# A vision tower on one core: segments 0 and 1 ahead of the C products, the expert bias turn behind the scan, dt's bias in the row copy, split first taps

## The chip, the cores and the metric

One core of a Trainium2 chip runs the whole program in one launch. The metric is the device time of one execution in microseconds (us). Three runs of the kernel before took 129.21, 129.32 and 129.43 us; their median is 129.32 us.

## The reference

Eight images of 128x128 pixels give 512 tokens of width 192. Three stages follow, each added to the token:

```
h = layernorm(patches(x with its 4 shifts)) @ W + b            # token embedding, 512 x 192
u = layernorm(h)
z, xBC, dt = split(u @ W_in)                                   # 384 | 384+64+64 | 6 heads
dt  = softplus(dt + dt_bias)
xBC = silu(causal_conv_4_taps(xBC) + conv_b);  x, B, C = split(xBC)
y   = scan(x*dt, -exp(A_log)*dt, B, C) + D*x                   # sequences of 64, one chunk each
h  += rmsnorm(y * silu(z)) * norm_w @ W_out
h  += mixture of 9 experts(layernorm(h))                       # top-1 of 9, expert 0 always
```

Everything is float32. Of the layer's parts the change touches the second half's layer norm, the input projection, the dt path, the scan's segment sums, the gated norm and the place where the experts' first biases are transposed.

## The kernel before, in words

All five engines run lists of instructions that are written out by hand; an engine runs its list strictly in order and waits on counted semaphores. Nothing is planned at run time: what stands earlier in an engine's list runs earlier.

The 512 tokens are four tiles of 128; tiles 0 and 1 are half 0, tiles 2 and 3 half 1. The token embedding is computed on TensorE for half 0, then half 1 (L1146), with sums of squares in quarter-width column groups (`quad`, L1097). Each half then goes through two norms: `token_squares` (L1137) gives VectorE the variance of the embedding's norm, `centred` and `scaled` write h, `moments`, `variances` and `normalise` make u (L751); GpSimd takes the inverse roots (L451).

Around the change TensorE's list reads, in order: turn half 0 of u (L1196 in `turn`), `token_squares(1)`, six transposes that turn the experts' first biases (L1228, the bias turn), four projections of xBC for half 0 (`project_xbc(n, 0)`, L1209), `project_z(0, 0)` (L1217), turn half 1, `project_z(1, 0)`, the dt projection of all four tiles (L1243: eight matmuls in four column groups of 32, one group per tile), `project_xbc(0, 1)`, the transpose of dt's rows (L1249), three more xBC projections, and the rest of z. The projection of half 0 waits until ScalarE has copied the turned u out of PSUM (`keep_turned(0)`, L583).

ScalarE's list there: `keep_turned(0)`, the copy of the turned expert biases b1 (L603), three `last_tap` of half 0 (L610: tap times weight plus bias), `keep_turned(1)`, the copy of dt's rows (L633), `last_tap(0, 1)`, softplus as Abs, Exp, Ln (L636 to L638), `last_tap(1, 1)`, two more, the Silu of the convolution, the Silu of z, and the Exp of the segment sums (`decay`, L649).

VectorE adds the other three taps (`conv`, L833), adds dt's bias (L847), forms dt and A*dt (L851, L853), masks the C products (L860), multiplies (L868, L873), gates y by z (L886), adds the squares (L893), takes the gated variance (L902), and adds the mixed output to h (`mixed`, L920). GpSimd multiplies A*dt into the stairs (L483), the input of `segments`.

After the convolution TensorE's list reads: C products (L1315), `segments(0)`, `segments(1)` (L1264), turns of x (L1271), `segments(2)`, `segments(3)`, the scan (`skip_term`, `ssd`), then `y_sums(0)` (L1300), `out_projection(0)`, `out_projection(1)` (L1307), `y_sums(1)`, `out_projection(2)`, `out_projection(3)`, and the turn of the second layer norm's output. From there on it is the experts: hidden layer, gelu on ScalarE, down projection (L1395, L1399, L1408), with gathers and scatters of rows issued by GpSimd (L496, L504, L511).

Of the kernel before, what the change touches and what calls it, by code (L numbers as in the profile page):

```python
# [15 lines left out]
ALU = mybir.AluOpType  # L16
ACT = mybir.ActivationFunctionType
AX = mybir.AxisListType

P = 128  # L20
TOKENS, D = 512, 192
TILES = TOKENS // P
# [8 lines left out]
QW = P // QUADS  # L31
DH = D // 2
DI, DS, NH, HD = 384, 64, 6, 64
NC4 = (DI + 2 * DS) // P
TAPS = 4
# [55 lines left out]
def vit_tower(nc, xT_d, wtok_d, const_d, vec_d, win_d, wout_d, ws_d, b2_d, w1a_d, w1b_d, w2_d, rows_d, base_d, out_d):  # L91
    ctx = ExitStack()
    with ctx:
        def sb(name, shape, dt=FP32):
            return ctx.enter_context(nc.sbuf_tensor(name, shape, dt))

        def sem(name):
            return ctx.enter_context(nc.semaphore(name))
# [69 lines left out]
        minus_half = sb("minus_half", [P, TILES])  # L168
        rstd = sb("rstd", [P, TILES])
        table_out = sb("table_out", [P, 1])  # L170
        dtx = sb("dtx", [P, TILES, NH])
        dta = sb("dta", [P, TILES, NH])
        dt = sb("dt", [P, TILES, NH])
        adt = sb("adt", [P, TILES, NH])
# [99 lines left out]
        dt_turned = sem("dt_turned")  # L274
        z_ready = sem("z_ready")
        zs_ready = sem("zs_ready")
        dt_biased = sem("dt_biased")
        softplus_ready = sem("softplus_ready")
        a_ready = sem("a_ready")
        adt_ready = sem("adt_ready")  # L280
# [152 lines left out]
        def _(pool):  # L433
# [66 lines left out]
            def gather_base(j):  # L500

                if j >= 4:
                    pool.wait_ge(result_ready, TILES + j - 3)
                pool.indirect_dma_start(hb[:, j % 4], None, base_d,  # L504
                                        bass.IndirectOffsetOnAxis(ap=tok_u[:, j:j + 1], axis=0)
                                        ).then_inc(base_gathered[j % 4], 16)
# [13 lines left out]
            pool.wait_ge(base_stored, 16 * TILES)  # L520
            for j in range(4):
                gather_base(j)
            pool.wait_ge(out_stored, 16)
            pool.wait_ge(targets_ready, 1)
            for j in range(NR):
# [1 line left out]
                if j + 4 < NR:  # L527
                    gather_base(j + 4)
            pool.wait_ge(spare_targets_ready, 1)
            pool.wait_ge(overflow_known, 1)  # L530
            spare = pool.value_load(who_i[0:1, OVER:OVER + 1], min_val=0, max_val=OVER)
            for o in range(OVER):
                with pool.If(spare < OVER - o):
                    j = NR + o
# [8 lines left out]
        def _(act):  # L543
            done = [0]

            def link(ins):
                done[0] += 1
                ins.then_inc(act_done, 1)
                act.wait_ge(act_done, done[0])
# [49 lines left out]
            act.activation(ea[:], vec[:, V_ALOG:V_ALOG + NH], ACT.Exp).then_inc(a_ready, 1)  # L599
            keep_square_rows(1)  # L600
            keep_turned(0)
            act.wait_ge(b1_turned, 1)
            act.activation(b1[:], ps[:, 0, 0:NE * FC].rearrange("p (f e) -> p e f", e=NE), ACT.Copy).then_inc(b1_ready, 1)  # L603

            def last_tap(n, half):

# [23 lines left out]
                last_tap(n, 0)  # L630
            keep_turned(1)
            act.wait_ge(dt_projected, 1)
            act.activation(part[:, 0:P], ps[:, 4, 0:P], ACT.Copy).then_inc(dt_copied, 1)  # L633
            last_tap(0, 1)
            act.wait_ge(dt_biased, 1)
            link(act.activation(dta[:], dtx[:], ACT.Abs))  # L636
            link(act.activation(dta[:], dta[:], ACT.Exp, scale=-1.0))
            act.activation(dta[:], dta[:], ACT.Ln, bias=1.0).then_inc(softplus_ready, 1)  # L638
            last_tap(1, 1)
# [15 lines left out]
            def square_gated(half):  # L655

                for c in range(DC):
                    act.wait_ge(y_gated, half * DC + c + 1)
                    act.activation(sq[:, c, HALF[half]], acc[:, c, HALF[half]], ACT.Square).then_inc(y_squared, 1)

            square_gated(0)
            square_gated(1)
            fetch_table(ACT.Exp)

# [54 lines left out]
        def _(dve):  # L719
            done = [0]  # L720

            def link(ins):
                done[0] += 1
                ins.then_inc(dve_done, 1)
                dve.wait_ge(dve_done, done[0])
# [21 lines left out]
            def normalise(tiles, roots, normed):  # L747

                dve.wait_ge(rstd_ready, roots)
                for i in tiles:  # L750
                    dve.tensor_scalar(u[:, i], h[:, i, 0:D], bna[:, i, 0:1], rstd[:, i:i + 1],  # L751
                                      ALU.subtract, ALU.mult).then_inc(normed, 1)
# [17 lines left out]
            def token_mean(half):  # L770

                r = PAIR[half]
                b = TB[2 * half]
                dve.wait_ge(projected, half + 1)
                link(dve.tensor_scalar(neg_mean[:, r], ps[:, b:b + 2, D], -1.0 / FEATS, None, ALU.mult))
                link(dve.tensor_tensor(square[:, r], neg_mean[:, r], neg_mean[:, r], ALU.mult))
# [33 lines left out]
            moments(1, 2)  # L810
            variances((0, 1))
            normalise((0, 1), 2, u_ready)
            token_mean(1)
            token_variance(1)
            centred(2)
# [5 lines left out]
            moments(3, 4)  # L821
            variances((2, 3))

            def conv(n, half):

                c = (n + 3) % NC4
                cols = HALF[half] if n < NC4 - 1 else slice(0, TOKENS)
                dve.wait_ge(last_tap_ready, half * (NC4 - 1) + n + 1)
                for k in range(1, TAPS):
                    w = vec[:, V_CW + c * TAPS + TAPS - 1 - k:V_CW + c * TAPS + TAPS - k]  # L830
                    a3 = acc[:, c, cols].rearrange("p (b l) -> p b l", l=SEQ)[:, :, k:]
                    p3 = ps[:, c, cols].rearrange("p (b l) -> p b l", l=SEQ)[:, :, 0:SEQ - k]
                    ins = dve.scalar_tensor_tensor(a3, p3, w, a3, ALU.mult, ALU.add)  # L833
                    if k < TAPS - 1:
                        link(ins)
                    else:
                        ins.then_inc(conv_ready, 1)

            conv(0, 0)
            normalise((2, 3), 4, u_ready)  # L840
            conv(1, 0)
            conv(2, 0)

            dve.wait_ge(dt_turned, 1)
            dtb = vec[:, V_DTB:V_DTB + NH].unsqueeze(1).to_broadcast([P, TILES, NH])
            dt_rows = ps[:, 4, P:2 * P].rearrange("p (t n) -> p t n", n=QW)[:, :, 0:NH]
            dve.tensor_tensor(dtx[:], dt_rows, dtb, ALU.add).then_inc(dt_biased, 1)  # L847
            conv(0, 1)
            dve.wait_ge(softplus_ready, 1)
            dve.wait_ge(a_ready, 1)  # L850
            link(dve.scalar_tensor_tensor(dt[:], dtx[:], 0.0, dta[:], ALU.max, ALU.add))  # L851
            eab = ea[:].unsqueeze(1).to_broadcast([P, TILES, NH])
            dve.scalar_tensor_tensor(adt[:], dt[:], -1.0, eab, ALU.mult, ALU.mult).then_inc(adt_ready, 1)  # L853
            conv(1, 1)
# [71 lines left out]
                dve.tensor_copy(uT[0:KB, 1, HALF[half]], ps[0:KB, TURN[1], HALF[0]]).then_inc(u2T_ready[half], 1)  # L926

            add_squares(0)
            gated_variance(0)
            gate(1)  # L930
            dve.wait_ge(rstd_ready, 5)
            mixed(0)
            add_squares(1)
            mixed(1)
            moments(0, TILES + 1)
            moments(1, TILES + 2)
# [154 lines left out]
        def _(pe):  # L1091
# [110 lines left out]
            def project_xbc(n, half):  # L1202
# [7 lines left out]
                              start=(k == 0), stop=(k == 1))  # L1210
                last.then_inc(xbc_ready, 1)

            def project_z(c, half):

                cols = HALF[half]
                for k in range(2):
                    last = mm(ps[:, ZB[c], cols], win[:, k, c * P:(c + 1) * P], uT[0:DH, k, cols],  # L1217
                              start=(k == 0), stop=(k == 1))
                if half:
                    last.then_inc(z_ready, 1)  # L1220

            pe.wait_ge(consts_loaded, 16)
            turn(0, u_ready, ln1_parts, LN1[0], u_turned)
            pe.wait_ge(csc_ready, 1)
            token_squares(1)
            pe.wait_ge(b1_loaded, 16)
            for f in range(FC):
                last = pe.transpose(ps[:, 0, f * NE:(f + 1) * NE], b1r[:, f * P:(f + 1) * P], ident[0:NE, 0:NE])  # L1228
            last.then_inc(b1_turned, 1)
            pe.wait_ge(win_loaded, 16)  # L1230
            pe.wait_ge(uT_ready[0], 2)
            project_xbc(0, 0)
            pe.wait_ge(b1_ready, 1)
            for n in range(1, NC4):
                project_xbc(n, 0)
            pe.wait_ge(h_ready, TILES)
            project_z(0, 0)
            turn(1, u_ready, ln1_parts, LN1[1], u_turned, TOKENS // 2)
            project_z(1, 0)
            pe.wait_ge(uT_ready[1], 2)  # L1240
            for k in range(2):
                for i in range(TILES):
                    last = mm(ps[i * QW:(i + 1) * QW, 4, 0:P], win[:, k, DI:DI + QW],  # L1243
                              uT[0:DH, k, i * P:(i + 1) * P], start=(k == 0), stop=(k == 1),
                              skip_group_check=True, tile_position=(0, i * QW))
            last.then_inc(dt_projected, 1)
            project_xbc(0, 1)
            pe.wait_ge(dt_copied, 1)
            pe.transpose(ps[:, 4, P:2 * P], part[:, 0:P], ident).then_inc(dt_turned, 1)  # L1249
# [53 lines left out]
            def out_projection(i):  # L1303
# [4 lines left out]
                              start=(c == 0), stop=(c == DC - 1))  # L1308
                last.then_inc(out_projected, 1)

            pe.wait_ge(conv_silu_ready, 2)
            for i in range(TILES):
                for b in range(2):
# [1 line left out]
                    last = mm(ps[b * SEQ:(b + 1) * SEQ, 3, i * SEQ:(i + 1) * SEQ], acc[0:DS, 3, t], Ct[0:DS, t],  # L1315
                              start=True, stop=True, skip_group_check=True, tile_position=(0, b * SEQ))
            last.then_inc(cb_ready, 1)
            pe.wait_ge(conv_ready, NC4 + 1)
            pe.wait_ge(dt_biased, 1)
            segments(0)  # L1320
            segments(1)
            pe.wait_ge(conv_silu_ready, NC4 + 1)
            turn_x(0)
            turn_x(1)
# [10 lines left out]
            skip_term(1)  # L1335
            ssd(2)
            ssd(3)
            pe.wait_ge(wout_scaled, DC)
            y_sums(0)
            out_projection(0)  # L1340
            out_projection(1)
            y_sums(1)
            out_projection(2)
            out_projection(3)
            turn_parts = (slice(0, P), slice(P, D))
# [231 lines left out]
```

## Time and profile before

| what | value |
|---|---|
| runs, us | 129.21, 129.32, 129.43 (median 129.32) |
| profiled execution, us | 129.64 |
| its span, us | 127.7 |
| granted TensorE clock, mean over the span | 0.988 |
| TensorE matmul busy | 115.5 us, 90% of the span, 902 records |
| weight loads busy | 93.0 us, 73% |
| VectorE / ScalarE / GpSimd busy | 65.9 / 51.3 / 39.8 us |
| chain that ended last, by engine | TensorE 67%, VectorE 15%, ScalarE 6%, DMA 5% |

The span is the profiled execution's instructions from the first to the last; 1.94 us of its 129.64 us lie outside. A float32 matmul stands in the trace as two passes, so eight matmuls are sixteen records. The chain of waits is followed back from the last instruction; a time that stands in it is time by which the end would have come earlier only if nothing else was late in its place.

### The profile page before, as it was taken

To read this page: it belongs to the slowest core of one execution; us is meant where nothing else is said; L and a number is where in the kernel's file an instruction comes from. 1 tells how busy PE (TensorE), PEld (TensorE's weight loads), DVE (VectorE), ACT (ScalarE), POOL (GpSimd) and SP (SyncE) were. 2 spreads that over 40 slices of the span, in tenths; PEclk is the share of its full clock that TensorE was granted. 3 is DMA by queue.
4 is the path that set the end of the run, shared out by engine and by line. 5 is a ranking of instruction groups with operands and counts; after the bars stand their busy time and mean duration, and the time that the engine had idled before them with its cause. 6 is when DMAs were issued, how large, how long until landed. Compare 5 with 4: busy or idle time off the path is not lost.

```text
span 127.7 us, 2477 instructions
## 1 busy us (share of the span) xinstructions
PE 115.5 (90%) x902; PEld 93.0 (73%) x902; DVE 65.9 (52%) x225; ACT 51.3 (40%) x134; POOL 39.8 (31%) x66
## 2 busy tenths in 40 slices
PE   5966899999999979988898999999999999999930
PEld 2324455977878856877686558999999999999930
DVE  1199991541997894779651867548133023211130
ACT  4144433632435999533103583004613531551300
POOL 7200000220295540002420007872566552333150
PEclk9999999999999999999999999999999999999995
DMA  3999999999999999994004001497552311200010
GB/s 38 362 404 394 350 332 290 264 314 303 322 311 317 306 294 287 297 298 153 0 0 128 0 0 29 114 85 137 152 88 44 64 23 31 46 8 0 4 36 18
DMA packets 13287, 21.23 MB, mean 166 GB/s; under 512 B 1752, under 2 KB 9290, under 8 KB 13274
## 3 DMA queue, kind: packets, MB, share of 16 engines
q1 hardware_dynamic: 11978, 18.95, 48.7%
q0 software_dynamic: 1152, 1.93, 9.2%
q10 hardware_dynamic: 144, 0.17, 1.2%
q8 instruction: 8, 0.13, 0.4%
q14 instruction: 5, 0.04, 0.1%
HBM read 19.51 MB, written 1.97 MB: 168 GB/s over the span
## 4 chain that ended last, share of the span: by engine, by line
PE 67%; DVE 15%; ACT 6%; DMA 5%; issue 2%; POOL 1%; SPq 1%; POOLq 0%
PE ps L1408 13%; PE ps L1395 8%; PE ps L1146 7%; PE ps L1378 6%; PE ps L1399 5%; DVE arena L763 5%; DMA arena<-wtok_dram 5%; PE ps L1359 5%; PE ps L1097 4%; DVE arena L833 4%; PE ps L1209 4%; PE ps L1367 2%; PE ps L1307 2%; PE ps L1196 2%; PE ps L1354 1%
## 5 line engine op out<-in xcount | busy, mean ns | idle before, releaser
L696 ACT ACTIVATE arena<-ps,b 128x128 f32<-128x128 f32 x48 | 13.2, 375 | 28.0 <-PE ps L1399 28.0
L451 POOL TENSOR_TENSOR rstd<-var,minus_half 128x2 f32<-128x2 f32 x8 | 5.5, 697 | 45.5 <-DVE var L785 24.3
L1408 PE MATMUL ps<-w,arena 128*128 128x192 f32 x96 | 17.0, 328 | 0.0
L1066 DVE SCALAR_TENSOR_TENSOR arena<-ps,arena 128x192 f32<-128x192 f32 x8 | 3.3, 418 | 25.3 <-PE ps L1408 21.0
L1408 PEld LDWEIGHTS ps<-w,arena 128*128 128x128 f32 x96 | 15.4, 190 | 0.2
L1146 PE MATMUL ps<-arena 128*128 128x193 f32 (+1 forms) x64 | 13.1, 342 | 2.6 <-DVE arena L763 2.6
L1146 PEld LDWEIGHTS ps<-arena 128*128 128x128 f32 (+1 forms) x64 | 10.2, 189 | 6.5 <-DVE arena L763 4.9
L763 DVE SCALAR_TENSOR_TENSOR arena<-arena,vec 128x192 f32<-128x192 f32 (+1 forms) x31 | 12.5, 418 | 1.6 <-ACT arena L564 0.7
L511 POOL DMA_INDIRECT out<-arena,tok_w x8 | 8.0, 1005 | 15.9 <-DVE arena L1066 14.3
L1395 PE MATMUL ps<-xr,w1a 128*128 128x128 f32 x96 | 12.0, 275 | 0.0
L496 POOL DMA_INDIRECT arena<-expert_rows,tok_u x8 | 7.9, 982 | 13.2 <-DVE tok_u L993 11.1
L1395 PEld LDWEIGHTS ps<-xr,w1a 128*128 128x128 f32 x96 | 11.7, 192 | 0.0
L833 DVE SCALAR_TENSOR_TENSOR arena<-ps,vec,arena 128x252 f32<-128x252 f32 (+5 forms) x21 | 10.5, 510 | 0.9 <-ACT arena L610 0.3
L504 POOL DMA_INDIRECT arena<-token_base,tok_u x8 | 7.7, 959 | 5.5 <-DMA token_base<-h 3.4
L1378 PE MATMUL ps<-w,arena 128*128 128x192 f32 x48 | 8.4, 328 | 0.0
L1378 PEld LDWEIGHTS ps<-w,arena 128*128 128x128 f32 x48 | 7.7, 190 | 0.2 <-issue 0.2
L1209 PE MATMUL ps<-uT,win 96*128 96x256 f32 x32 | 7.5, 385 | 0.0
L1399 PE MATMUL ps<-xr,w1b 64*128 64x128 f32 x96 | 7.5, 289 | 0.0
L564 ACT ACTIVATE arena<-arena,vec 128x192 f32<-128x192 f32 (+1 forms) x8 | 3.7, 457 | 9.3 <-DMA arena<-wtok_dram 9.3
L1097 PE MATMUL ps<-arena,vec 128*32 128x256 f32 (+4 forms) x80 | 7.2, 410 | 0.0
L1359 PE MATMUL ps<-uT,w1a 128*128 128x256 f32 x24 | 6.2, 393 | 0.6 <-DVE uT L926 0.6
L1399 PEld LDWEIGHTS ps<-xr,w1b 64*128 64x128 f32 x96 | 6.0, 187 | 1.0
(182 smaller groups left out, 182.4 us busy)
## 6 DMA issues: line engine op xcount, KB each, us to landing
w<-w_dram SPq DMA_DIRECT2D x9, 576.0 KB, 12.6
w1a<-w1a_dram SPq DMA_DIRECT2D x9, 384.0 KB, 11.0
arena<-wtok_dram SPq DMA_DIRECT2D x7, 480.0 KB, 7.3
w1b<-w1b_dram SPq DMA_DIRECT2D x18, 96.0 KB, 11.2
arena<-xT_dram SPq DMA_DIRECT2D x6, 256.0 KB, 8.6
win<-win_dram SPq DMA_DIRECT2D x1, 676.5 KB, 12.0
token_base<-h SPq DMA_DIRECT2D x4, 96.5 KB, 3.5
expert_rows<-u SPq DMA_DIRECT2D x1, 384.0 KB, 2.6
```

Of the source, the lines that this page charges most:

```text
L511: pool.indirect_dma_start(out_d, bass.IndirectOffsetOnAxis(ap=tok_w[:, j:j + 1], axis=0), y_s[:, j % 4], None, bounds_check=TOKENS - 1, oo ...
L696: last = act.activation(hT[:, j % 2, f * P:(f + 1) * P], ps[:, l1_bank(j, f), l1_cols(f)], ACT.Gelu, bias=bias[:, f:f + 1])
L763: ins = dve.scalar_tensor_tensor(wc[0:n, t, 0:D], wtok[0:n, t, s], g, wc[0:n, t, 0:D], ALU.mult, ALU.add)
L833: ins = dve.scalar_tensor_tensor(a3, p3, w, a3, ALU.mult, ALU.add)
L1097: return mm(ps[q * QW:q * QW + rows, bank, cols], lhs, rhs, start=(n < QUADS), stop=(n >= total - QUADS), skip_group_check=True, tile_posi ...
L1146: last = mm(ps[:, TB[i], 0:D + 1], xT[0:n, t, i * P:(i + 1) * P], wc[0:n, t], start=(t == 0), stop=(t == KT - 1), skip_group_check=True)
L1209: last = mm(ps[:, c, cols], win[:, k, XC0 + c * P:XC0 + (c + 1) * P], uT[0:DH, k, cols], start=(k == 0), stop=(k == 1))
L1359: mm(ps[:, UB[f], HALF[half]], w1a[:, 0, f * P:(f + 1) * P], uT[:, 0, HALF[half]], start=(half == 0), stop=False, skip_group_check=True)
L1378: last = mm(ps[:, DB[i % 2], 0:D], hT0[:, f, i * P:(i + 1) * P], w2[:, 0, f], start=(f == 0), stop=(f == FC - 1))
L1395: mm(ps[:, l1_bank(j, f), l1_cols(f)], w1a[:, e, f * P:(f + 1) * P], xr[:, j % 2, 0], start=(f < 2), stop=False, skip_group_check=True)
L1399: last = mm(ps[:, l1_bank(j, f), l1_cols(f)], w1b[r, e, f // 2], xr[r, j % 2, 1], start=False, stop=True, skip_group_check=True, tile_posi ...
L1408: last = mm(ps[:, 4 + j % 2, 0:D], hT[:, j % 2, f * P:(f + 1) * P], w2[:, expert(j), f], start=(f == 0), stop=(f == FC - 1))
```

## The change

TensorE: `token_squares(1)` stands ahead of the turn of half 0. The bias turn leaves its place before the projections and stands behind `ssd(3)`, in PSUM bank 3 in place of bank 0. The dt projection is split: tiles 0 and 1 between `project_xbc(3, 0)` and `project_z(0, 0)`, tiles 2 and 3 where all four stood. `segments(0)` and `segments(1)` stand ahead of the C products and wait for A*dt and for `conv(1, 1)`. `out_projection(0)` stands ahead of `y_sums(0)`.

ScalarE: the copy of b1 moves between the two `square_gated`. The copy of dt's rows adds dt's bias, one value per row; Abs reads the turned rows from PSUM.

VectorE: dt's bias column is picked from constants ahead of `token_mean(1)`; the add of dt's bias is gone, and dt is formed from PSUM. `conv(0, 0)` does its first tap, then `normalise((2, 3))`, then its other two. `gate(1)` stands ahead of `gated_variance(0)`, and `add_squares(1)` ahead of the wait for the first gated root and `mixed(0)`.

GpSimd: the load of the overflow count into a register stands behind the first four base gathers, ahead of the scatters, not behind them.

```diff
@@ GpSimd
                 gather_base(j)
+            pool.wait_ge(overflow_known, 1)
+            spare = pool.value_load(who_i[0:1, OVER:OVER + 1], min_val=0, max_val=OVER)
             pool.wait_ge(out_stored, 16)
...
             pool.wait_ge(spare_targets_ready, 1)
-            pool.wait_ge(overflow_known, 1)
-            spare = pool.value_load(who_i[0:1, OVER:OVER + 1], min_val=0, max_val=OVER)
@@ ScalarE
             keep_turned(0)
-            act.wait_ge(b1_turned, 1)
-            act.activation(b1[:], ps[:, 0, 0:NE * FC].rearrange("p (f e) -> p e f", e=NE), ACT.Copy).then_inc(b1_ready, 1)
...
             act.wait_ge(dt_projected, 1)
-            act.activation(part[:, 0:P], ps[:, 4, 0:P], ACT.Copy).then_inc(dt_copied, 1)
+            act.wait_ge(dtb_ready, 1)
+            act.activation(part[:, 0:P], ps[:, 4, 0:P], ACT.Identity, bias=dtb_col[:]).then_inc(dt_copied, 1)
             last_tap(0, 1)
-            act.wait_ge(dt_biased, 1)
-            link(act.activation(dta[:], dtx[:], ACT.Abs))
+            act.wait_ge(dt_turned, 1)
+            dt_rows = ps[:, 4, P:2 * P].rearrange("p (t n) -> p t n", n=QW)[:, :, 0:NH]
+            link(act.activation(dta[:], dt_rows, ACT.Abs))
...
             square_gated(0)
+            act.wait_ge(b1_turned, 1)
+            act.activation(b1[:], ps[:, 3, 0:NE * FC].rearrange("p (f e) -> p e f", e=NE), ACT.Copy).then_inc(b1_ready, 1)
             square_gated(1)
@@ VectorE
             normalise((0, 1), 2, u_ready)
+            dve.wait_ge(consts_loaded, 16)
+            own = ident.rearrange("p (t n) -> p t n", n=QW)[:, :, 0:NH]
+            dtb = vec[:, V_DTB:V_DTB + NH].unsqueeze(1).to_broadcast([P, TILES, NH])
+            link(dve.tensor_tensor(dtb_pick[:], own, dtb, ALU.mult))
+            dve.tensor_reduce(dtb_col[:], dtb_pick[:], AX.XY, ALU.add).then_inc(dtb_ready, 1)
             token_mean(1)
...
-            conv(0, 0)
+            conv(0, 0, (1,))
             normalise((2, 3), 4, u_ready)
+            conv(0, 0, (2, 3))
             conv(1, 0)
             conv(2, 0)
-            dve.wait_ge(dt_turned, 1)
-            dve.tensor_tensor(dtx[:], dt_rows, dtb, ALU.add).then_inc(dt_biased, 1)
             conv(0, 1)
...
-            link(dve.scalar_tensor_tensor(dt[:], dtx[:], 0.0, dta[:], ALU.max, ALU.add))
+            link(dve.scalar_tensor_tensor(dt[:], dt_rows, 0.0, dta[:], ALU.max, ALU.add))
...
             add_squares(0)
+            gate(1)
             gated_variance(0)
-            gate(1)
+            add_squares(1)
             dve.wait_ge(rstd_ready, 5)
             mixed(0)
-            add_squares(1)
             mixed(1)
@@ TensorE
+            def project_dt(half):
+                for k in range(2):
+                    for i in (2 * half, 2 * half + 1):
+                        last = mm(ps[i * QW:(i + 1) * QW, 4, 0:P], win[:, k, DI:DI + QW],
+                                  uT[0:DH, k, i * P:(i + 1) * P], start=(k == 0), stop=(k == 1),
+                                  skip_group_check=True, tile_position=(0, i * QW))
+                return last
...
             pe.wait_ge(consts_loaded, 16)
-            turn(0, u_ready, ln1_parts, LN1[0], u_turned)
             pe.wait_ge(csc_ready, 1)
             token_squares(1)
-            pe.wait_ge(b1_loaded, 16)
-            for f in range(FC):
-                last = pe.transpose(ps[:, 0, f * NE:(f + 1) * NE], b1r[:, f * P:(f + 1) * P], ident[0:NE, 0:NE])
-            last.then_inc(b1_turned, 1)
+            turn(0, u_ready, ln1_parts, LN1[0], u_turned)
             pe.wait_ge(win_loaded, 16)
             pe.wait_ge(uT_ready[0], 2)
-            project_xbc(0, 0)
-            pe.wait_ge(b1_ready, 1)
-            for n in range(1, NC4):
+            pe.wait_ge(square_rows_copied, 2)
+            for n in range(NC4):
                 project_xbc(n, 0)
             pe.wait_ge(h_ready, TILES)
+            project_dt(0)
             project_z(0, 0)
             turn(1, u_ready, ln1_parts, LN1[1], u_turned, TOKENS // 2)
             project_z(1, 0)
             pe.wait_ge(uT_ready[1], 2)
-            for k in range(2):
-                for i in range(TILES):
-                    last = mm(ps[i * QW:(i + 1) * QW, 4, 0:P], win[:, k, DI:DI + QW],
-                              uT[0:DH, k, i * P:(i + 1) * P], start=(k == 0), stop=(k == 1),
-                              skip_group_check=True, tile_position=(0, i * QW))
-            last.then_inc(dt_projected, 1)
+            project_dt(1).then_inc(dt_projected, 1)
             project_xbc(0, 1)
...
+            pe.wait_ge(adt_ready, 1)
+            segments(0)
+            pe.wait_ge(conv_ready, NC4 + 1)
+            segments(1)
             pe.wait_ge(conv_silu_ready, 2)
             for i in range(TILES):
...
             last.then_inc(cb_ready, 1)
-            pe.wait_ge(conv_ready, NC4 + 1)
-            pe.wait_ge(dt_biased, 1)
-            segments(0)
-            segments(1)
...
             ssd(3)
+            pe.wait_ge(b1_loaded, 16)
+            for f in range(FC):
+                last = pe.transpose(ps[:, 3, f * NE:(f + 1) * NE], b1r[:, f * P:(f + 1) * P], ident[0:NE, 0:NE])
+            last.then_inc(b1_turned, 1)
             pe.wait_ge(wout_scaled, DC)
+            out_projection(0)
             y_sums(0)
-            out_projection(0)
             out_projection(1)
             y_sums(1)
+            pe.wait_ge(b1_ready, 1)
             out_projection(2)
             out_projection(3)
```

## Rows read from the trace of the kernel before

**Rows 1.** Chain of waits, in order: start us, length us, engine and line.

```profile
31.83 0.47 PE ps L1228 x6
32.30 0.02 issue
32.32 3.69 PE ps L1209 x16
...
39.89 0.56 ACT arena L610
...
40.84 1.28 ACT L638
...
42.84 0.49 DVE arena L833
...
47.96 0.63 ACT arena L623
```

**Rows 2.** Busy time by stretch: window, length, PE, PEld, DVE, ACT, POOL, clock, DMA.

```profile
63.88:121.75 57.87, 57.27 (x436) 50.81 (x436) 22.36 (x101) 20.19 (x62) 23.01 (x24) 1.00 0.27 53
```

**Rows 3.** Timeline, all engines, 31.3 to 32.3: start us, us, instruction, idle before.

```profile
31.32 0.50 PE L1137 MATMUL ps<-mean,square_rows 128*128 128x1 f32 x4
...
31.52 0.65 ACT L583 ACTIVATE uT<-ps 96x256 f32<-96x256 f32 x2 [0.88 <-PE ps L1196]
...
31.76 0.54 PE L1228 MATMUL ps<-cst,b1r 9*128 9x9 f32 x6
```

**Rows 4.** Timeline of PE around two column-group stretches, short windows.

```profile
28.98 0.65 PE L1146 MATMUL ps<-arena 128*128 128x193 f32 x3
...
29.30 0.33 PE L1146 MATMUL ps<-arena 128*128 128x193 f32 x1
29.56 0.64 PE L1097 MATMUL ps<-arena,vec 128*32 128x256 f32 x8
...
30.13 0.43 PE L1146 MATMUL ps<-arena 96*128 96x193 f32 x1
...
38.15 0.64 PE L1243 MATMUL ps<-uT,win 96*32 96x128 f32 x16
...
38.72 0.70 PE L1209 MATMUL ps<-uT,win 96*128 96x256 f32 x2
```

**Rows 5.** Timeline, single rows of DVE and PE that cover or wait.

```profile
31.09 0.16 DVE L775 TENSOR_SCALAR neg_mean<-ps 128x2 f32<-128x2 f32 x1 [3.23 <-PE ps L1146]
...
40.00 0.18 DVE L847 TENSOR_TENSOR dtx<-ps,vec 128x24 f32<-128x24 f32 x1 [0.32 <-PE ps L1249]
...
46.67 0.68 PE L1315 MATMUL ps<-arena 64*64 64x64 f32 x16 [0.66 <-ACT arena L621]
```

**Rows 6.** Timeline of PE, DVE and POOL from the scan to `mixed(1)`.

```profile
55.47 0.93 PE L1291 MATMUL ps<-arena 64*64 64x64 f32 x48
56.96 0.58 PE L1300 MATMUL ps<-ones,arena 128*128 128x1 f32 x4 [0.56 <-DVE arena L893]
57.40 2.20 PE L1307 MATMUL ps<-wout,arena 128*128 128x192 f32 x12
...
57.57 0.16 DVE L902 TENSOR_SCALAR var<-ps 128x2 f32<-128x2 f32 x1 [0.76 <-PE ps L1300]
57.77 1.09 DVE L886 TENSOR_TENSOR arena<-ps,arena 128x256 f32<-128x256 f32 x3
58.77 0.41 DVE L920 SCALAR_TENSOR_TENSOR h<-ps,rstd,h 128x192 f32<-128x192 f32 x1
...
59.89 0.41 DVE L920 SCALAR_TENSOR_TENSOR h<-ps,rstd,h 128x192 f32<-128x192 f32 x1
...
57.81 0.72 POOL L451 TENSOR_TENSOR rstd<-var,minus_half 128x2 f32<-128x2 f32 x1 [11.69 <-DVE var L902]
```

**Rows 7.** POOL's scatter timeline, and the register load by its line.

```profile
95.76 1.02 POOL L511 DMA_INDIRECT out<-arena,tok_w  x1 [0.84 <-issue]
...
L531 POOLq TENSOR_LOAD <-who_i x1: 489/489/489, 123.4 to 123.4; - x1
```

More of the change, by code:

```diff
@@ L170, in vit_tower @@
         table_out = sb("table_out", [P, 1])
-        dtx = sb("dtx", [P, TILES, NH])
+        dtb_pick = sb("dtb_pick", [P, TILES, NH])
+        dtb_col = sb("dtb_col", [P, 1])
         dta = sb("dta", [P, TILES, NH])
@@ L276, in vit_tower @@
         zs_ready = sem("zs_ready")
-        dt_biased = sem("dt_biased")
+        dtb_ready = sem("dtb_ready")
         softplus_ready = sem("softplus_ready")
@@ L822, in _, with conv @@
             variances((2, 3))
-            def conv(n, half):
+            def conv(n, half, taps=range(1, TAPS)):
                 c = (n + 3) % NC4
@@ L828, in conv @@
                 dve.wait_ge(last_tap_ready, half * (NC4 - 1) + n + 1)
-                for k in range(1, TAPS):
+                for k in taps:
                     w = vec[:, V_CW + c * TAPS + TAPS - 1 - k:V_CW + c * TAPS + TAPS - k]
@@ L837, in conv @@
                         ins.then_inc(conv_ready, 1)
-            conv(0, 0)
+            conv(0, 0, (1,))
             normalise((2, 3), 4, u_ready)
+            conv(0, 0, (2, 3))
             conv(1, 0)
             conv(2, 0)
-            dve.wait_ge(dt_turned, 1)
-            dtb = vec[:, V_DTB:V_DTB + NH].unsqueeze(1).to_broadcast([P, TILES, NH])
-            dt_rows = ps[:, 4, P:2 * P].rearrange("p (t n) -> p t n", n=QW)[:, :, 0:NH]
-            dve.tensor_tensor(dtx[:], dt_rows, dtb, ALU.add).then_inc(dt_biased, 1)
             conv(0, 1)
@@ L850, in _ @@
             dve.wait_ge(a_ready, 1)
-            link(dve.scalar_tensor_tensor(dt[:], dtx[:], 0.0, dta[:], ALU.max, ALU.add))
+            dt_rows = ps[:, 4, P:2 * P].rearrange("p (t n) -> p t n", n=QW)[:, :, 0:NH]
+            link(dve.scalar_tensor_tensor(dt[:], dt_rows, 0.0, dta[:], ALU.max, ALU.add))
             eab = ea[:].unsqueeze(1).to_broadcast([P, TILES, NH])
```

## The prediction

> **What bounds the kernel now.** I read the chain of waits first: it tells which engine each microsecond hangs on. From 31 to 39.9 us it stays on TensorE without a gap: the bias turn, then the xBC projections from 32.32 us, then z, dt and more xBC [rows 1]. At 39.89 us it goes over to ScalarE: `last_tap(0, 1)`, Abs, Exp, a table load of 1.28 us, Ln, `last_tap(1, 1)`. From 42.84 us VectorE's taps carry it, and from 47.96 us ScalarE again (Silu, z, Exp of the segments). At each handover the next engine starts as the one before ends, so a delay of `project_xbc(0, 1)` reaches the scan whole: I find no slack to swallow it.
>
> Second, busy time by stretch: from 63.88 to 121.75 us TensorE is busy for 57.27 of 57.87 us at full clock [rows 2]. Whatever the time of entering that stretch moves by, the end moves by. So two places matter: TensorE's list from 31 to 40 us, and the stretch between the scan and 63.88 us. Third, the timelines of these two places.
>
> **Part 1: token squares ahead of the turn of half 0.** The four token-square passes take 31.76 - 31.32 = 0.44 us of TensorE's list [rows 3]. Put first, they push the turn of u, and so ScalarE's two copies, back by that. The copies end at 31.52 + 0.65 = 32.17 us now, so at about 32.6 us then. The projections of xBC begin at 32.32 us, 0.15 us behind the copies; part of the 0.15 is the end of the bias turn, which would be gone. I take +0.42 us, bounds 0.36 and 0.44. What the swap buys, a variance that is ready 0.44 us earlier for half 1, sits behind TensorE's own queue: the turn of half 1 stands behind xBC and `project_z(0, 0)`, and TensorE gets there later than before, not earlier.
>
> **Part 2: the bias turn leaves.** It takes 0.47 us of the chain [rows 1], but in the shadow of ScalarE's copies: it runs from 31.76 to 32.30 us, the copies from 31.52 to 32.17 us [rows 3]. Without it TensorE idles until the copies end. I cost the removal at 0 here; if the copies did not hold TensorE it would be -0.5, a rival below. The copy of b1 on ScalarE waited on that turn and then idled; nothing hangs on it.
>
> **Part 3: dt in two groups.** Sixteen passes in four column groups take from 38.15 to 38.72 us: 0.57 us [rows 4]. Four tiles run side by side there, and each tile has four passes of its own (two halves of the contraction, two passes each). A group of two tiles still has four passes per tile, so both new groups should last as long as the one old group. The second stands where the old one stood: no change. The first is new work in TensorE's list, between xBC and z.
>
> Entering and leaving column groups costs too. Before the group at 29.56 us the passes came (29.30 - 28.98) / 2 = 0.16 us apart, and the group came 0.26 us after the last of them: +0.10 to enter [rows 4]. Leaving: the two passes behind the dt group began at 38.72 and at 38.72 + 0.70 - 0.38 = 39.04 us (0.38 is the length of such a pass), 0.32 apart, against 3.69 / 16 = 0.23 in the plain run of them [rows 1, 4]: +0.09. So the new group costs 0.57 + 0.10 + 0.09 = 0.76 us. Bounds: 0.43 if only four passes at a 0.11 us pace count and the changes of form are free; 1.1 if the eight passes of two tiles did not overlap (8 x 0.11 + 0.19). I take 0.76, which is nearest to the group of the same form.
>
> The Trainium skill says the same of the form changes: "Changing tiling mode (not just tile) drains the TensorE" (TensorEngine Tiling (Array Packing), section Tiling Modes, key properties). It speaks against this part of the change: one group more means two drains more. The trace agrees, with the 0.10 and 0.09 above. Were there no drain the sum would be lower by 0.19.
>
> **Part 4: dt's bias in the row copy.** The add on VectorE (0.18 us, behind a wait of 0.32) goes [rows 5]. But ScalarE's Abs, which waited for it, comes behind `last_tap(0, 1)` in ScalarE's list, and that one started at 39.89 us and takes 0.56; the add was done at 40.18. Removal: 0. The pick of the bias column (two small operations, 0.2 us each by the add's length) lies in the 3.23 us for which VectorE waits ahead of 31.09 us [rows 5]; uncovered it would cost 0.4. Abs and the forming of dt read PSUM in place of SBUF; the add read PSUM too and took 0.18, so I take 0, bounds -0.05 and +0.1.
>
> **Part 5: split taps, segments first.** The split lets `normalise((2, 3))` run ahead of two taps, about 1 us earlier; TensorE is not there yet (part 1), so 0. If xBC of half 1 came to wait on the two taps that now come later it would cost up to 1 us (two of 0.49, rows 1), but that projection starts at 38.72 us now [rows 4], over 1 us after the three taps would be through. C products: TensorE waits 0.66 us for the Silu ahead of them [rows 5], and segments would fill this hole; but the turn of x behind them waits for the last Silu, which starts at 47.96 us on the chain [rows 1] and ends at 48.59. The C products and both segments end near there already. 0.
>
> **Part 6: between scan and experts.** ssd ends at 55.47 + 0.93 = 56.40 us; its last pass issues near 56.2 [rows 6]. Then the list has the bias turn (0.5, rows 3), `out_projection(0)` (half of 2.06, so 1.03) and only then `y_sums(0)`, whose result comes 0.58 later [rows 6]: 56.33 + 0.54 + 1.03 + 0.58 = 58.5 us, against 56.96 + 0.58 = 57.54 now. So the gated variance moves from 57.57 to 58.5 and GpSimd's root from 57.81 to 58.75, ending at 59.5. VectorE has meanwhile done `gate(1)` (now 57.77 to 58.86, then from 56.7) and `add_squares(1)`, so `mixed(0)` comes at 59.6 instead of 58.77, and `mixed(1)` 0.33 behind it at 59.92, against 59.89 now, since `add_squares(1)` no longer lies between the two. Everything behind hangs on `mixed(1)`: +0.03. Bounds: -0.45 if the bias turn were free and `y_sums(0)` came at 58.0, and +0.3 if the copy of b1 or the turn ran long.
>
> **Part 7: GpSimd's register load.** The load takes 0.49 us at the end of the program now, while the last scatter is still writing [rows 7]: moving it gains nothing. Ahead of the first scatter (95.76 us, 0.84 us of issue before it) it may delay that scatter by 0 to 0.8 us. The queue behind holds the other scatters and base gathers 4 to 7, VectorE's results wait for those, and TensorE for the results; but TensorE idles only 0.6 us in that whole stretch [rows 2], so nothing that it needs from this queue is late now. 0, and up to +0.8 if that cover were gone.
>
> **The sum.** +0.42 (part 1) + 0.76 (part 3) + 0.03 (part 6) = +1.21 us. In the profiled execution, a span of 127.7 in 129.64 us, that makes 130.85. This execution lies 0.32 above the median of the runs, 129.32, so the forecast for the median is 129.32 + 1.2 = 130.5 us.
>
> **The rivals.**
>
> *The queue, not the copies, holds the projections* (the other side). The chain itself puts the bias turn straight ahead of the first projection, with 0.02 us between [rows 1]. If the projections followed TensorE's queue, they would start right behind the two turns, at about 31.8 instead of 32.32: -0.5 in place of +0.42, and in all -0.5 + 0.76 + 0.03 = +0.29, or about 0 with the cheap dt group of 0.43: 129.3 to 129.6, not slower. It decides if the copies of u end by 31.7 us. Against it: they are 0.65 us of ScalarE behind a turn that itself ends later.
>
> *The new dt group is nearly free*: two tiles run with half the rounds and beside their neighbours, 0 for the new group and -0.2 for the old: 0.42 - 0.2 + 0.03 = +0.25, 129.6 us. For it: the trace shows four groups side by side. Against it: 0.76 by the two groups read.
>
> *The scan's far side pays*: bias turn hidden, `mixed` 0.45 earlier: 1.21 - 0.48 = +0.73, 130.05 us. For it: TensorE idles 0.56 us before `y_sums(0)` now [rows 6]. Against it: `out_projection(0)` alone eats that.
>
> *Two tiles don't overlap*: 1.1 for the new group and +0.3 for the other: 0.42 + 1.1 + 0.3 + 0.03 = +1.85, 131.2 us.
>
> **How the numbers follow.** Forecast 0.66 (its own range 130.2 to 130.8); the far side pays 0.10; no overlap 0.08; queue 0.06; free group 0.04; something that I have not seen and that makes it faster 0.06. About 0.2%, 0.26 us, is what a measurement of this kernel can tell from no change. Slower: the first three, 0.84. Within the bound: the free group and two thirds of the queue, 0.08. Faster: the unseen and the rest of the queue, 0.08. The range from 129.8 to 131.0 leaves out the queue, the free group, the unseen and half of the case without overlap, 0.2 in all.
>
> **What would show it.** The first xBC projection near 32.7 us with TensorE idle for almost 1 us ahead of it; a dt group near 36.3 us that takes 0.55 or more; `project_xbc(0, 1)` 1.2 us late and every step of the chain late by the same up to the gate; `y_sums(0)` behind `out_projection(0)` and `mixed(1)` at the old distance from the gate; the rest shifted whole. The forecast is wrong if the first projection starts by 32.4 us, if the distance from gate to the experts shrinks by more than 0.4 us, or if the stretch from 40 to 48 us is shorter than it was.

## The result and the profile after

The changed kernel takes 130.46 us (median of 4 runs, 130.32 to 130.65), the kernel before 129.27 us beside it (129.21 to 129.43): ratio 1.0091, 95% interval 1.0074 to 1.0109. It is slower by 1.2 us, against a forecast of 130.5 us. The profiled execution of after took 130.49 us with a span of 128.6.

The chain of waits of the changed kernel (start us, length us, engine and line) is the counterpart of [rows 1]; it goes on here to the first expert layer.

```profile
30.71 0.34 PE ps L1143 x4
31.05 0.48 PE ps L1202 x4
31.53 0.79 issue
32.31 3.69 PE ps L1215 x16
36.01 0.56 PE ps L1223 x8
36.56 1.06 PE ps L1232 x4
37.63 0.44 PE ps L1202 x4
38.06 0.87 PE ps L1232 x4
38.93 0.56 PE ps L1223 x8
39.49 1.08 PE ps L1215 x4
...
40.59 0.56 ACT arena L609
...
43.51 0.49 DVE arena L841
...
48.63 0.63 ACT arena L622
...
57.07 0.47 PE ps L1346 x6
57.54 1.17 PE ps L1313 x6
58.72 0.35 PE ps L1306 x4
...
59.09 0.17 DVE var L908
...
59.33 0.97 POOL rstd L452
...
60.32 0.74 DVE h L926 x2
...
64.84 2.75 PE ps L1370 x12
```

In the same stretch the chain of before has these steps beside those of [rows 1]:

```profile
31.05 0.44 PE ps L1196 x4
31.49 0.34 PE ps L1137 x4
...
36.01 0.86 PE ps L1217 x4
36.88 0.48 PE ps L1196 x4
...
63.88 2.83 PE ps L1359 x12
```

The first line of each chain follows the embedding's last pass. That pass ended at 31.05 us in the profile of before and at 30.71 in that of after: this execution of before began its embedding 0.34 us later, with nothing of the change ahead of it. So the two spans differ by only 0.9 us (127.7 and 128.6) where the medians differ by 1.2, and distances have to be taken from the embedding's end. In the table "first xBC" is the distance from there to the first xBC projection, "gate(0)" that from there to VectorE's first gate, and the next columns go on from step to step, by the starts of the instructions in each timeline (us; the embedding's last pass is counted as 0.33 long).

| kernel | first xBC | gate(0) | gate(0) to mixed(1) | mixed(1) to 12th hidden pass | then to the end |
|---|---|---|---|---|---|
| before | 1.27 | 23.64 | 5.20 | 6.44 | 61.40 |
| after | 1.60 | 24.66 | 5.29 | 6.55 | 61.40 |
| e1 one dt group | 1.60 | 23.90 | 5.29 | 6.50 | 61.40 |
| e2 turn first | 1.23 | 24.28 | 5.28 | 6.60 | 61.41 |
| e3 turn first, bias turn twice | 1.22 | 24.28 | 5.28 | 6.44 | 61.41 |
| e4 sums first | 1.61 | 24.66 | 4.93 | 6.51 | 61.41 |
| e5 bias turn back | 1.60 | 24.66 | 4.83 | 6.48 | 61.40 |
| e6 load last | 1.61 | 24.66 | 5.29 | 6.58 | 61.42 |
| e7 best | 1.22 | 23.17 | 4.82 | 6.70 | 61.40 |
| e8 front undone | 1.22 | 23.53 | 5.30 | 6.77 | 61.40 |
| e9 split alone | 1.27 | 24.35 | 5.19 | 6.44 | 61.40 |
| e11 gate order | 1.27 | 23.64 | 4.83 | 6.57 | 61.40 |
| e12 best, filled | 1.22 | 23.18 | 4.82 | 6.44 | 61.41 |

After minus before: +1.02 in front of the gate, +0.09 from the gate to `mixed(1)`, +0.11 from there into the experts, 0 behind: +1.22 us, against 1.19 by the medians. The last column is the same in all thirteen. Busy time by stretch shows it too (window, length, then PE, PEld, DVE, ACT and POOL busy, clock, DMA), from the turns behind the first hidden passes to the end; first after, then before:

```profile
67.59:128.61 61.02, 55.19 (x430) 49.01 (x427) 21.73 (x98) 19.93 (x61) 23.61 (x24) 1.00 0.26 53
```

```profile
66.71:127.73 61.02, 55.19 (x429) 49.00 (x427) 21.73 (x98) 19.89 (x61) 23.57 (x24) 0.98 0.26 53
```

The same length to the hundredth: what enters late ends late. The mean of 0.98 in before comes from its last 3 us, granted the lower level (0.5); that lies behind TensorE's part of the chain, which ends at 121.73 us.

### The profile page after: what moved, and what is told of

Same layout as the page of the kernel before. It is cut to its first block, busy times and chain, and to the rows that moved or that the text cites. A ratio compares the mean times of both kernels' runs of the same rounds, so it can differ in the third digit from the quotient of the medians.

```text
span 128.6 us, 2481 instructions
## 1 busy us (share of the span) xinstructions
PE 116.1 (90%) x902; PEld 93.3 (73%) x902; DVE 66.2 (51%) x226; ACT 51.4 (40%) x134; POOL 40.1 (31%) x66
## 4 chain that ended last, share of the span: by engine, by line
PE 69%; DVE 13%; ACT 6%; DMA 4%; issue 3%; POOL 2%; SPq 1%; POOLq 0%; DVEq 0%
PE ps L1419 12%; PE ps L1406 8%; PE ps L1152 7%; PE ps L1389 6%; PE ps L1410 5%; DVE arena L766 5%; PE ps L1370 4%; DMA arena<-wtok_dram 4%; PE ps L1103 4%; DVE arena L841 4%; PE ps L1215 4%; PE ps L1378 2%; PE ps L1202 2%; PE ps L1232 1%; PE ps L1365 1%
## 5 line engine op out<-in xcount | busy, mean ns | idle before, releaser
L1215 PEld LDWEIGHTS ps<-uT,win 96*128 96x128 f32 x32 | 5.8, 190 | 2.0 <-issue 1.0
```

The source lines that it names most:

```text
L1215: last = mm(ps[:, c, cols], win[:, k, XC0 + c * P:XC0 + (c + 1) * P], uT[0:DH, k, cols], start=(k == 0), stop=(k == 1))
```

## The experiments

All were timed in five rounds. The kernel before beside them took 129.27 us (e1 to e4), 129.38 us (e5, e7, e9, e11) and 129.35 us (e6, e8, e12); ratios are to that. Theory: dt's second group (0.76) and the swapped turn (0.3 to 0.4) make the difference, and the far side comes out even.

**e1: after, with dt in one group of four tiles at the later place** (`project_dt` takes a list of tiles there).

```diff
-            project_dt(0)
             project_z(0, 0)
 ...
-            project_dt(1).then_inc(dt_projected, 1)
+            project_dt(range(TILES)).then_inc(dt_projected, 1)
```

> The changed kernel (130.46 us) with dt projected for all four tiles in one group again, at the later place. Theory (a two-tile group lasts as long as a four-tile one, plus entering and leaving): the span between the first xBC projection and the first z projection shrinks from 4.19 to 3.53 us and the later dt group still takes 0.56 to 0.58, so 0.76 less, 129.7 us. Rival (the group runs nearly free beside its neighbours, and four tiles take longer than two): 130.2 to 130.5 us.

129.69 us, ratio 1.0034 [1.0019, 1.0049]: about 0.75 us less than after. The gate comes 24.66 - 23.90 = 0.76 us earlier, the rest is as in after. The one group of sixteen passes takes 38.63 - 38.06 = 0.57 us in PE's timeline, each group of eight in after 0.56 in the chain above.

**e9: before, with dt's split alone.** The same edit from the other side: `project_dt(0)` ahead of `project_z(0, 0)`, `project_dt(1)` in place of the loop over four tiles.

> The kernel before (129.27 us) with one edit of the change: dt projected in two groups, tiles 0 and 1 ahead of the first z projection. Theory (a group of two tiles lasts as long as one of four, plus 0.2 for entering and leaving column groups): 0.76 more, 129.95 to 130.1 us. Rival (half the tiles, half the time): 0.3 to 0.4 more, about 129.6 us.

130.08 us, ratio 1.0051 [1.0033, 1.007]. PE's timeline of e9, the counterpart of [rows 4]:

```profile
32.19 3.69 PE L1209 MATMUL ps<-uT,win 96*128 96x256 f32 x16
35.81 0.63 PE L1217 MATMUL ps<-uT,win 96*32 96x128 f32 x8
36.37 1.13 PE L1226 MATMUL ps<-uT,win 96*128 96x256 f32 x4
...
38.74 0.63 PE L1217 MATMUL ps<-uT,win 96*32 96x128 f32 x8
```

Eight passes on two tiles, and 0.56 us to the next form, as long as sixteen on four. The gate is 0.71 late, the rest as in before: the split alone is 0.7 us, from both sides.

**e2: after, with the turn of half 0 ahead of the token squares again.**

```diff
+            turn(0, u_ready, ln1_parts, LN1[0], u_turned)
             pe.wait_ge(csc_ready, 1)
             token_squares(1)
-            turn(0, u_ready, ln1_parts, LN1[0], u_turned)
```

> The changed kernel with the turn of half 0 ahead of the token squares of half 1 again; the bias turn stays behind the scan. Theory (ScalarE's copies of u hold the projections): they begin 0.33 to 0.44 us earlier, the turn of half 1 follows TensorE's list and not VectorE's later norm, so 130.0 to 130.15 us. Rival (TensorE's queue holds the projections): both orders fill the same list, no change, 130.46 us.

130.17 us, ratio 1.0079 [1.0063, 1.0095]. The first projection comes 1.60 - 1.23 = 0.37 us earlier behind the embedding, and so does the gate. The median is 0.29 lower than after's, by the ratios 0.15, with intervals of 0.2 on either side: just short of what was expected. The times alone would not settle it; the steps of the table do.

**e3: e2, with six more transposes of b1 where the bias turn once stood.**

```diff
+            pe.wait_ge(b1_loaded, 16)
+            for f in range(FC):
+                pe.transpose(ps[:, 0, f * NE:(f + 1) * NE], b1r[:, f * P:(f + 1) * P], ident[0:NE, 0:NE])
             pe.wait_ge(win_loaded, 16)
```

> As the kernel with the turn of half 0 first, and the six bias transposes are done twice: once in their old place ahead of the projections (this result is not used) and once behind the scan. Theory (the copies hold the projections, the bias turn lies in their shadow): the same time as without the extra turn, within 0.1 us, 130.0 to 130.2 us. Rival (the queue holds them): 0.47 us more than without it, about 130.5 us.

129.99 us, ratio 1.0056 [1.0041, 1.0072]. PE's timelines of e2 and of e3, the last squares and the first projections:

```profile
30.86 0.51 PE L1143 MATMUL ps<-mean,square_rows 128*128 128x1 f32 x4
31.81 3.69 PE L1215 MATMUL ps<-uT,win 96*128 96x256 f32 x16 [0.45 <-issue]
```

```profile
31.23 0.50 PE L1143 MATMUL ps<-mean,square_rows 128*128 128x1 f32 x4
31.67 0.53 PE L1243 MATMUL ps<-cst,b1r 9*128 9x9 f32 x6
32.18 3.69 PE L1215 MATMUL ps<-uT,win 96*128 96x256 f32 x16
```

From the squares to the projections it is 0.95 us in both. The six transposes fill a hole of 0.45 us and cost nothing; had the queue held the projections, e3 would be 0.47 longer than e2. It is 0.18 shorter by the medians, with intervals that overlap; neither theory has that. By the table the front is equal, and 0.16 lies behind `mixed(1)` (6.44 against 6.60), where the edit touches nothing.

**e4: after, with `y_sums(0)` ahead of `out_projection(0)`, and e5: after, with the bias turn and the copy of b1 in their old places.**

```diff
-            out_projection(0)
             y_sums(0)
+            out_projection(0)
```

> The changed kernel with the sums of squares of half 0 ahead of its output projection again; the VectorE order stays. Theory (the sums come 1.0 us later because of that projection, and the gated variance, GpSimd's root and both mixed steps hang on them): the sums' result 0.95 us earlier, then the second output projection holds mixed(1), so 0.3 to 0.45 less, 130.0 to 130.15 us. Rival (the sums are not on the path, mixed(1) hangs on the output projection anyway): no change, 130.46 us.

> The changed kernel (130.46 us) with the bias turn and its copy in their old places ahead of the projections. Theory (in front it lies in the shadow of the copies of u, 0.79 us in which TensorE idles; behind the scan it pushes the output projections and sums by 0.5 us): the first projection stays where it is relative to the end of the embedding, 1.93 us behind it, mixed(1) comes 0.4 to 0.55 us nearer to the gate, 129.9 to 130.05 us. Rival (the bias turn behind the scan is hidden by VectorE's squares): no change, 130.46 us, or 0.1 more if its copy delays the projections.

e4: 130.17 us, ratio 1.0081 [1.0063, 1.0099]; e5: 130.07 us, ratio 1.0047 [1.0031, 1.0064]; both 0.02 above the upper end of what was expected. For e4 the intervals overlap with after's, and the gain is read from the steps: from gate to `mixed(1)` 4.93 in place of 5.29. In e5 the first projection is where it was (1.60), so the bias turn in front is free there as well, and from gate to `mixed(1)` it is 4.83 in place of 5.29: the 0.46 us of the turn stand on the path whole. In e4 the variance comes early, and then `mixed(1)` waits for the projection's passes instead (DVE's timeline of e4):

```profile
58.31 0.15 DVE L908 TENSOR_SCALAR var<-ps 128x2 f32<-128x2 f32 x1
...
59.41 0.41 DVE L926 SCALAR_TENSOR_TENSOR h<-ps,rstd,h 128x192 f32<-128x192 f32 x1
60.21 0.42 DVE L926 SCALAR_TENSOR_TENSOR h<-ps,rstd,h 128x192 f32<-128x192 f32 x1 [0.39 <-PE ps L1313]
```

**e11: before, with VectorE's order of after (`gate(1)` ahead of the variance, `add_squares(1)` ahead of `mixed(0)`) and `out_projection(0)` ahead of `y_sums(0)`**, no bias turn between.

> The kernel before with the order of the changed kernel behind the scan, without the bias turn there: on VectorE gate(1) ahead of the gated variance and the squares of half 1 ahead of mixed(0), on TensorE out_projection(0) ahead of the sums. Theory (that order pays once the bias turn is away: gate to mixed(1) is 5.20 us before, 5.29 in the changed kernel, 4.75 here): 0.4 to 0.5 less, 128.8 us. Rival (the order itself is neutral, GpSimd's root sets the pace): 129.2 to 129.3 us.

129.05 us, ratio 0.9973 [0.996, 0.9986], smaller than expected: gate to `mixed(1)` shrinks by 0.37 (5.20 to 4.83), but 0.13 of it is lost behind `mixed(1)` (6.57 against 6.44). So the far side of after is two parts that all but cancel: -0.37 for the new order, +0.46 for the bias turn, +0.09.

**e6: after, with GpSimd's register load back at the end.**

```diff
-            pool.wait_ge(overflow_known, 1)
-            spare = pool.value_load(who_i[0:1, OVER:OVER + 1], min_val=0, max_val=OVER)
             pool.wait_ge(out_stored, 16)
 ...
             pool.wait_ge(spare_targets_ready, 1)
+            pool.wait_ge(overflow_known, 1)
+            spare = pool.value_load(who_i[0:1, OVER:OVER + 1], min_val=0, max_val=OVER)
```

> The changed kernel with GpSimd's register load back behind the last scatter. Theory (the load lies beside the last scatter's writing there, and ahead of the first scatter its delay is swallowed): no change, 130.35 to 130.55 us; the first scatter begins 0 to 0.8 us earlier. Rival (the load delays the scatters and the results behind them): 0.2 to 0.8 less.

130.72 us, ratio 1.0099 [1.0081, 1.0117]: no gain. It lies 0.17 above what was expected, by the ratios 0.1 above after, with intervals that overlap. The scatters in POOL's timeline, first after, then e6 (the counterparts of [rows 7]):

```profile
99.48 1.02 POOL L512 DMA_INDIRECT out<-arena,tok_w  x1 [3.61 <-DVE arena L1072]
...
108.70 1.01 POOL L512 DMA_INDIRECT out<-arena,tok_w  x1 [1.71 <-DVE arena L1072]
...
123.85 0.98 POOL L512 DMA_INDIRECT out<-arena,tok_w  x1 [0.96 <-DVE arena L1072]
```

```profile
96.43 1.02 POOL L512 DMA_INDIRECT out<-arena,tok_w  x1 [0.96 <-DVE arena L1072]
...
108.89 1.01 POOL L512 DMA_INDIRECT out<-arena,tok_w  x1 [2.24 <-DVE arena L1072]
...
124.04 0.98 POOL L512 DMA_INDIRECT out<-arena,tok_w  x1 [0.96 <-DVE arena L1072]
```

With the load ahead GpSimd sits idle for 3.61 us before the first scatter, with it at the end for 0.96. By the fourth scatter that is caught up: it comes 15.15 us ahead of the last one in both (108.70 and 123.85, 108.89 and 124.04).

**e8: after, with e1's and e2's edits together.**

> The changed kernel with the two edits undone that carry the forecast: the turn of half 0 first again, dt in one group again; all else stays, the bias turn behind the scan too. Theory (these two are the whole loss but for 0.2 us): the embedding's end to the gate takes 23.9 to 24.0 us as before, gate to mixed(1) 5.29 as in the changed kernel, 129.35 to 129.55 us. Rival (the two overlap, or another edit costs as well): above 129.7 us, or below 129.2.

129.55 us, ratio 1.0009 [0.9998, 1.0019]: with the two front edits undone the change is worth nothing measurable. The gate is 0.11 earlier than in before, the far side 0.10 later, and 0.33 are lost behind `mixed(1)`.

**e7: a version of its own: e8, with the bias turn in its old place and `project_z(0, 0)` moved behind xBC of half 1; and e12: e7, with one filler matmul ahead of the hidden layer.** The lines are against after; `dummy` is in e12 alone, and its result is not used.

```diff
-            project_dt(0)
-            project_z(0, 0)
             turn(1, u_ready, ln1_parts, LN1[1], u_turned, TOKENS // 2)
 ...
+            project_z(0, 0)
             project_z(2, 0)
 ...
+            dummy(UB[0], TOKENS // 2)
```

> A version meant to beat both: the changed kernel with the turn of half 0 first, the bias turn in its old place, dt in one group, and z's first projection (0, 0) moved from ahead of the turn of half 1 to behind the last xBC projection. Theory (the turn of half 1 then follows the xBC projections as soon as u is there, 0.55 us earlier than before; split taps make u of half 1 ready in time; behind the scan 0.45 less): 128.2 to 128.4 us. Rival (u of half 1 or VectorE's taps hold the front, so that only the far side pays): 128.8 us.

> The version meant to beat both (128.72 us) with one more matmul of 256 columns into an unused bank behind the turn of half 0 of the second norm, where TensorE idles 0.83 us; its result is not used. Open: from that turn to the hidden layer's first pass took 1.30 to 1.33 us in some kernels and 1.45 to 1.56 in others. Theory (the longer idle time of TensorE brings the slow restart): with 0.4 us of the idle time filled the lag goes, 1.30 to 1.35, 128.45 to 128.55 us. Rival (the lag belongs to the waiting instructions ahead of that pass): the lag stays near 1.56, 128.7 us.

e7: 128.72 us, ratio 0.9951 [0.9933, 0.997]; e12: 128.43 us, ratio 0.9927 [0.9912, 0.9941]. Both beat the kernel before, e12 by 0.9 us. e7 missed what was expected by 0.3 to 0.5: the front gave 0.47 in place of 0.55, since the turn of half 1 now waits for `u` (0.26 us idle in PE's timeline of e7), the far side 0.38 in place of 0.45, and 0.26 were lost behind `mixed(1)` (6.70 against 6.44). That last loss is at TensorE's restart. PE's timeline, the turn of the second norm and the first hidden passes, for e7 and for e12:

```profile
61.52 0.73 PE L1202 MATMUL ps<-cst,u 128*128 128x128 f32 x4 [0.43 <-DVE u L754]
63.09 2.86 PE L1370 MATMUL ps<-uT,w1a 128*128 128x256 f32 x12 [0.83 <-DVE uT L932]
```

```profile
61.29 0.73 PE L1202 MATMUL ps<-cst,u 128*128 128x128 f32 x4 [0.44 <-DVE u L754]
61.85 0.60 PE L1157 MATMUL ps<-ones,mean 128*128 128x256 f32 x2
62.61 2.83 PE L1371 MATMUL ps<-uT,w1a 128*128 128x256 f32 x12 [0.16 <-DVE uT L932]
```

From the turn to the first hidden pass it is 1.57 us in e7 and 1.32 in e12, which has a filler in the hole: 0.25, and 0.29 by the medians. That the filling does it is not shown: before, e3 and e9 have no filler and no loss there either (6.44 in the table).

## Why the prediction was right

The mechanism and the total held: a predicted +1.21, +1.22 by the steps, +1.19 by the medians. Step by step:

- **Turn swap: mis-sized.** Predicted +0.42 with bounds of 0.36 and 0.44, measured +0.33 (1.60 against 1.27). The projections do wait for ScalarE's copies, with TensorE idle for 0.79 us ahead of them. The 0.33 has two parts. The copies begin 0.85 us behind the embedding's end in after and 0.47 in before, +0.38: in the chain the four squares take 0.34, and the turn behind them 0.48 in place of 0.44. The swap alone gives as much, 0.37 (e2) and 0.38 (e1 against e8). The prediction's 0.44 was the distance of two rows of the timeline; their starts overlap the pass that still runs, while the chain counts from the end of one step to the end of the next, and these lengths add up. The other part is -0.05: the projections begin 0.10 us behind the end of the copies in after, 0.15 in before. The prediction put part of the 0.15 to the end of the bias turn, but it is 0.10 in e3 too, where six such transposes stand there; what gives it is not shown. ACT's timelines of after and of e3:

```profile
31.56 0.65 ACT L584 ACTIVATE uT<-ps 96x256 f32<-96x256 f32 x2 [1.26 <-PE ps L1202]
```

```profile
31.43 0.65 ACT L584 ACTIVATE uT<-ps 96x256 f32<-96x256 f32 x2 [0.88 <-PE ps L1202]
```

- **Bias turn out of the front: 0, right.** Its place is idle time now; e3 and e5 put it back at no cost. The rival of the queue (-0.5) is out.
- **dt in two groups: right, 0.76.** In the chain the new group takes 0.56, and the z passes behind it 1.06 against 0.86, so +0.20 for the changes of form, where 0.19 was predicted. All of it stands behind the group in the chain; how it splits between entering and leaving is not settled, as PE's ends are modelled. The turn of half 1 gave 0.04 back (0.44 against 0.48). The free group (e9: 0.7) and the two tiles that don't overlap (1.1) are both out. By the rule of the Trainium skill quoted in the prediction (TensorEngine Tiling (Array Packing), section Tiling Modes) a change of mode drains TensorE. The 0.20 agrees, though no run here parts a drain from another cost of the change.
- **dt's bias: 0, right.** From `last_tap(0, 1)` to VectorE's tap on the chain it is 43.51 - 40.59 = 2.92 us, 2.95 in [rows 1]. No run moved this edit alone, nor those of the next point.
- **Segments first, split taps: 0, right.** From that tap to ScalarE's Silu it is 48.63 - 43.51 = 5.12 us in both kernels.
- **Far side: +0.09 for a predicted +0.03.** `y_sums(0)` comes behind the bias turn and the first half of the projection, as predicted. The root on GpSimd began 0.1 us earlier behind the gate than worked out, but took 0.96 where [rows 6] show 0.72. POOL's and DVE's timelines of after:

```profile
59.33 0.96 POOL L452 TENSOR_TENSOR rstd<-var,minus_half 128x2 f32<-128x2 f32 x1 [12.53 <-DVE var L908]
```

```profile
59.28 0.88 DVE L899 TENSOR_TENSOR arena<-arena 128x256 f32<-128x256 f32 x2
```

- **Register load: costless, as predicted, but by more room than was bounded.** The first scatter is delayed by some 2.7 us (3.61 against 0.96 of idle), not 0 to 0.8; the cover named, that TensorE needs nothing of this queue, held.
- **The restart at the hidden layer: not foreseen, +0.11.** That the total came out to 0.01 is luck: the front was forecast 0.16 too high (0.09 in the swap, 0.04 in the turn of half 1, 0.03 on the way to VectorE's tap), the far side and the restart 0.06 and 0.11 too low. PEld's and PE's timelines of after, and then of e5, where the restart is as in before:

```profile
64.62 1.92 PEld L1370 LDWEIGHTS ps<-uT,w1a 128*128 128x128 f32 x9 [0.84 <-issue]
64.84 1.89 PE L1370 MATMUL ps<-uT,w1a 128*128 128x256 f32 x8 [0.79 <-DVE uT L932]
```

```profile
64.26 2.29 PEld L1371 LDWEIGHTS ps<-uT,w1a 128*128 128x128 f32 x11 [0.84 <-issue]
64.29 2.44 PE L1371 MATMUL ps<-uT,w1a 128*128 128x256 f32 x10 [0.60 <-DVE uT L932]
```

The weights are loaded 0.1 us behind VectorE's copy in both (the copy ends at 64.51 and at 64.14), but the first pass follows 0.22 us behind the load in after and 0.03 in e5. In e7 and e8 the load itself comes late; in e11 the first pass is in time, and 0.13 is lost by the third. From the start of the turn to the end of VectorE's copy it is 1.18 to 1.19 us in all thirteen kernels, and the granted clock is 1.00 there in all, so neither the wait for that copy nor the clock tells those that lose from those that don't (before, e3, e9 and e12 lose nothing). The cause stays open.

Of the signs that the prediction named, one came true against it by the letter: the first projection began at 32.31 us, before 32.4. But this execution's embedding ended 0.34 us earlier; by the embedding's end of before it would be 31.05 + 1.60 = 32.65 us, near the 32.7 forecast. The stretch from `last_tap(0, 1)` to the Silu is 0.03 us shorter, far too little to speak for a rival, and from gate to `mixed(1)` it grew. The dt group is there, with 0.56 us, and `project_xbc(0, 1)` begins in the chain 8.78 us behind the embedding's end in place of 7.74: 1.04 late, not 1.2.

## What to carry to other kernels

Where an engine's list is the chain without slack, as TensorE's was here, a new group of passes is paid in full. A group of half the tiles cost as much as a whole one, since each tile still has all its rounds; splitting to start earlier pays only if something waits for the early half. When two short jobs stand in one list, the one whose result another engine must still copy goes first; the other then fills the hole. Take sizes of moved work from the chain, where they add up, and compare runs from a point that both reach before the change.

## What the runs showed of the hardware

- GpSimd's root over 128x2 took 0.96 us in the ten kernels (after, e1 to e3, e5 to e8, e11, e12) in which VectorE's add with both operands in SBUF began 0.04 to 0.05 us ahead of it, and 0.72 us in the three others: in before and e9 VectorE ran the gate beside it, which reads PSUM, and in e4 the add began 0.08 us behind it. The Trainium skill has such a rule: a VectorE instruction with two SBUF inputs contends with a GpSimd instruction that reads SBUF, and the order of issue decides which of the two is blocked (SBUF — State Buffer, section Who interferes with whom). These rows agree where GpSimd is second: it takes 0.24 us longer, less than the 0.38 us that the add still had to run. Where VectorE is second, in e4, its add takes 0.43 us as in the others, and no wait shows. No run here was made to test it.
- TensorE's passes behind a wait for VectorE's copy came up to 0.33 us late in some kernels (e8 by the table) and not in others, with the same instructions there; with a filler matmul in the wait (e12) they came in time. The cause is not shown.
- GpSimd's register load ran at 90.9 us, ahead of the base gathers' end, in 0.49 us, and still the first scatter behind it waited 2.7 us longer (e6 against after). GpSimd's idle time before that scatter is 3.17 to 3.79 us in the nine kernels with the load ahead and 0.84 to 0.96 in the four with it at the end. What the scatter waits for is not shown.
